# A graph-and-expert layer: padded rows, reordered loads, a wide first pass, and a scaling on ACT

### Which function is being tuned?

```python
x = x + gnn0(layernorm(x), edge_attr)   # messages summed by dst, / degree, update, gelu, layernorm
x = x + moe(layernorm(x))               # 8 experts, the best 2 for each node
x = x + gin(layernorm(x))               # sum of neighbours + (1 + eps) x, two products with batch norm
x = x + ffn(layernorm(x))               # weights merged from 8 task vectors, layernorm

# gnn0
msg = (node[head] + edge_attr) @ Wm.T + bm
agg = segment_sum(msg, tail) / maximum(deg, 1)
out = node + gelu(concat(node, agg) @ Wu.T + bu)

# gin
agg = segment_sum(x[src], dst)
h = (1 + eps) * x + agg
```

### What was edited?

Node rows come padded to 128 partitions, with a partition's tiles behind each other, in three loads; the expert rows in memory are padded likewise, so that a tile is one store and one gather instead of two. `w_upd` is loaded in two halves, behind the edge blocks of rounds 0 and 2. DVE's preparation of the edge tables is reordered, and its first 0/1 matrices no longer wait for the loop count. In the second count product the first pass takes eight banks (384 features wide in the split, five buffers) and the second four. ACT scales the bias, and the wait for GpSimd's iota stands at the first use.

```diff
+PASSES = ([[(f, q) for q in range(3) for f in (0, 1)], [(f, q) for q in range(3) for f in (2, 3)]],
+          [[(f, q) for q in range(3) for f in (0, 1)] + [(2, 0), (2, 1)], [(2, 2), (3, 0), (3, 1), (3, 2)]])
+PARTS_OF = ([(0, 256), (256, 256)], [(0, 384), (256, 256)])
+PART_SLOTS, LEAD = (8, 5), (5, 3)
...
             def load_x(to):
-                sp.dma_start(to[0:MAIN, :, :], x_rows[0:MAIN, :, :]).then_inc(x_in, 16)
-                sp.dma_start(to[MAIN:TP, :, :], x_rows[MAIN:TP, :, :]).then_inc(x_in, 16)
-
-            load_x(H)
+                for t in range(0, TILES, GROUP):
+                    sp.dma_start(to[:, t:min(t + GROUP, TILES), :], a["x"][:, t:min(t + GROUP, TILES), :]).then_inc(x_in, 16)
+
+            load_x(HR)
             sp.dma_start(w_msg, a["w_msg"]).then_inc(wmsg_in, 16)
-            sp.dma_start(w_upd, a["w_upd"]).then_inc(wupd_in, 16)
...
             for i in range(SIDE):
                 one_round(i)
+                if i == 0:
+                    sp.dma_start(w_upd[:, KT:2 * KT, :], a["w_upd"][:, KT:2 * KT, :]).then_inc(wupd_in, 16)
+                if i == 2:
+                    sp.dma_start(w_upd[:, 0:KT, :], a["w_upd"][:, 0:KT, :]).then_inc(wupd_in, 16)
...
-                for at, to in ((0, MAIN), (MAIN, TP)):
-                    sp.dma_start(by_pick(picked_rows)[t, at:to, :, :], H[at:to, t, :].unsqueeze(1).broadcast_to([to - at, 2, D]))\
-                      .then_inc(h1_stored, 16)
+                sp.dma_start(by_pick(picked_rows)[t], HR[:, t, :].unsqueeze(1).broadcast_to([P, 2, D])).then_inc(h1_stored, 16)
...
             for t in range(TILES):
-                for at, to in ((0, MAIN), (MAIN, TP)):
-                    sp.dma_start(back[t][at:to, :, :], by_pick(expert_rows)[t, at:to, :, :]).then_inc(gathered[t], 16)
+                sp.dma_start(back[t], by_pick(expert_rows)[t]).then_inc(gathered[t], 16)
...
             pl.wait_ge(side_copied, KT + 1 + TILES)
-            pl.wait_ge(degrees_known, 1)
-            for t in range(TILES + 1):
-                if t < TILES:
-                    if t >= 2:
-                        pl.wait_ge(own_ready, t - 1)
-                    pl.tensor_scalar(bias_part[t % 2], joint_b, has_edge[:, t:t + 1], None, ALU.mult).then_inc(bias_parts, 1)
-                if t >= 1:
-                    pl.wait_ge(bias_parts, t)
-                    pl.tensor_tensor(own[t - 1], own[t - 1], bias_part[(t - 1) % 2], ALU.add).then_inc(own_ready, 1)
+            for t in range(TILES):
+                pl.wait_ge(bias_parts, t + 1)
+                pl.tensor_tensor(own[t], own[t], bias_part[t % 2], ALU.add).then_inc(own_ready, 1)
...
+            ac.wait_ge(degrees_known, 1)
+            for t in range(TILES):
+                if t >= 2:
+                    ac.wait_ge(own_ready, t - 1)
+                nc.scalar.activation(bias_part[t % 2], joint_b, ACT.Copy, scale=has_edge[:, t:t + 1]).then_inc(bias_parts, 1)
...
-            for k in range(TILES + 5):
-                for t in (0, 1) if k == 0 else (k + 1,):
-                    if t < TILES:
-                        normalized(2, t, X[:, t, :], h2_ready)
+            for k in range(TILES + LEAD[1]):
+                if k == 0:
+                    normalized(2, 0, X[:, 0, :], h2_ready)
                 if k < TILES:
                     ac.wait_ge(h2_ready, k + 1)
                 split_half(1, k)
+                if k + 1 < TILES:
+                    normalized(2, k + 1, X[:, k + 1, :], h2_ready)
...
             hots(0, 0)
+            n_rounds = rounds(ve)
+            ve.reg_load(window[0], rng[1:2, 0:1])
+            place = Place(ve)
+            place.advance()
...
             def hots_of(g, ts):
 
                 n = len(ts)
+                if g == 0:
+                    ve.wait_ge(consts, 11)
...
             ve.wait_ge(rows_in, 16)
-            ve.wait_ge(consts, 11)
...
+                            part = part_view(flat, layer, r * TILES + s)
+                            for f, q in sorted(PASSES[layer][r]):
+                                c, w = SPANS[q]
+                                at = f * P - PARTS_OF[layer][r][0]
+                                opens = s == 0 and flat is hi_flat
+                                b = take((name, f, q)) if opens else bank((name, f, q))
+                                mm = nc.tensor.matmul(b[:, 0:w], part[:, at:at + P],
+                                                      AT3[:, s, c:c + w], start=opens, stop=False, skip_group_check=True)
...
-        "x": g["x"],
+        "x": np.pad(g["x"].reshape(TILES, TP, D).transpose(1, 0, 2), ((0, P - TP), (0, 0), (0, 0))),
```

More of the change, by code:

```diff
@@ L20 @@
 GROUP = 4
+X_LOADS = 3
 SLOTS = 3
@@ L51 @@
 PICKS = 2 * TILES
-PICK_ROWS = TP * (1 + PICKS)
+PICK_ROWS = P * (1 + PICKS)
 CHUNKS_MAX = EXPERTS + (2 * NODES - EXPERTS) // CHUNK
@@ L69, in psum_jobs @@
 def psum_jobs():
-    jobs = [("agg_in", 0, c, f) for c in range(NC3) for f in range(2)]
+    jobs = [("agg_in", f, q) for f, q in PASSES[0][0]]
     jobs += [("deg",), ("deg_T",)]
-    jobs += [("agg_in", 1, c, f) for c in range(NC3) for f in range(2)]
+    jobs += [("agg_in", f, q) for f, q in PASSES[0][1]]
     for t in range(TILES + LAG):
@@ L84, in psum_jobs @@
     jobs += [("rank", last - 1), ("router", last), ("rank", last), ("index", last - 1), ("index", last)]
-    jobs += [("gin", r, c, f) for r in range(2) for c in range(NC3) for f in range(2)]
+    jobs += [("gin", f, q) for r in range(2) for f, q in PASSES[1][r]]
     jobs += [("up", h, c) for h in range(8) for c in range(NC3)]
@@ L130, in gnn_ffn_kernel @@
         XR = sb("X", [P, TILES * D])
-        H = sb("H", [TP, TILES, D])
+        HR = sb("H", [P, TILES, D])
+        H = HR[0:TP, :, :]
         HT = sb("HT", [P, KT, NODES])
@@ L252, in gnn_ffn_kernel @@
         moe_o = [view(U, 1536 + s * SUB * D, P, SUB, D) for s in range(2)]
-        back = [view(U, t * 2 * D, TP, 2, D) if t < TILES - 1 else view(HTf, 0, TP, 2, D) for t in range(TILES)]
+        back = [view(U, t * 2 * D, P, 2, D) if t < TILES - 1 else view(HTf, 0, P, 2, D) for t in range(TILES)]
         w1 = view(W, 4096, P, KT, HID)
@@ L267, in gnn_ffn_kernel, with part_view @@
         ffn_hidden = view(U, 0, P, 2, NODES)
-        hi_half, lo_half = (v[:, :, :].rearrange("p a (b d) -> p (a b) d", b=2) for v in (hi, lo))
+        hi_flat, lo_flat = (v[:, :, :].rearrange("p a d -> p (a d)") for v in (hi, lo))
+        def part_view(flat, layer, k):
+            room, width = PARTS_OF[layer][0][1], PARTS_OF[layer][k // TILES][1]
+            at = k % PART_SLOTS[layer] * room
+            return flat[0:TP, at:at + width]
         psum = [ctx.enter_context(nc.psum_tensor(f"psum{b}", [P, 512], F32)) for b in range(BANKS)]
@@ L477, in tile, with slot_reader @@
             return ap[:, :, t * TP:(t + 1) * TP]
[L479 to L484, removed]
+        def slot_reader(layer, k):
+            if k >= PART_SLOTS[layer]:
+                return layer * 2 * TILES + k - PART_SLOTS[layer] + 1
+            return layer * 2 * TILES
         block = ctx.enter_context(nc.Block())
@@ L541, in _ @@
                 sp.wait_ge(counts_restored, 16)
-            load_x(X)
-            sp.dma_start(picked_rows[0:TP, :].rearrange("p (h d) -> p h d", h=2), zeros[0:TP, :].bitcast(F32).unsqueeze(1)
-                         .broadcast_to([TP, 2, D // 2])).then_inc(dummy_set, 16)
+            load_x(XR[:, :].rearrange("p (t d) -> p t d", t=TILES))
+            sp.dma_start(picked_rows[0:P, :].rearrange("p (h d) -> p h d", h=2), zeros[:, :].bitcast(F32).unsqueeze(1)
+                         .broadcast_to([P, 2, D // 2])).then_inc(dummy_set, 16)
+            sp.dma_start(expert_rows[P:PICK_ROWS, :].rearrange("(m p) d -> m p d", p=P)[:, TP:P, :].rearrange("m p (h d) -> m (p h) d", h=2),
+                         zeros[0:PICKS, :].bitcast(F32).unsqueeze(1).broadcast_to([PICKS, 2 * (P - TP), D // 2])).then_inc(pads_set, 16)
             def by_pick(rows):
-                return rows[TP:PICK_ROWS, :].rearrange("(k t p) d -> t p k d", k=2, t=TILES)
+                return rows[P:PICK_ROWS, :].rearrange("(k t p) d -> t p k d", k=2, t=TILES)
             def load_weights(s, e):
@@ L582, in _ @@
             sp.dma_start(w2, a["w2"]).then_inc(landed["w2"], 16)
-            full(sp, ("gin", 1, NC3 - 1, 1))
+            full(sp, ("gin", KT - 1, NC3 - 1))
             sp.dma_start(gfc1, a["gfc1"]).then_inc(landed["tv_w1"], 16)
@@ L628, in _ @@
                              pattern=[[1, TP]], channel_multiplier=-1).then_inc(consts, 1)
-            pl.iota(pick_row, pattern=[[TP, PICKS]], base=TP, channel_multiplier=1,
+            pl.iota(pick_row, pattern=[[P, PICKS]], base=P, channel_multiplier=1,
                     allow_small_or_imprecise_dtypes=True).then_inc(consts, 1)
@@ L661, in _ @@
             pl.wait_ge(rows_in, 16)
-            pl.wait_ge(x_in, 64)
+            pl.wait_ge(x_in, 32 * X_LOADS)
             for t in range(TILES):
@@ L778, in split_half @@
```

(140 more changed lines are left out.)

10 lines of the change are left out of this document (6 added, 4 removed).

### Where does the old version spend its time?

The page is one execution under the profiler, slowest core; times in us unless marked ns, Lnnn a source line. Parts: engine busy times, 40 slices in busy tenths (PEclk is TensorE's granted clock), DMA queues, the critical chain, the costliest instruction groups (busy, mean ns, idle before and its releaser), DMA issues.

```text
span 869.3 us, 14794 instructions
## 1 busy us (share of the span) xinstructions
PE 720.7 (83%) x5068; PEld 453.8 (52%) x5068; DVE 494.1 (57%) x1433; ACT 190.1 (22%) x355; POOL 234.9 (27%) x275
## 2 busy tenths in 40 slices
PE   2288999999978996886399992899999999698864
PEld 1155555555546783455355551788555555454421
DVE  6198997999889214986433334960232021611978
ACT  6012322111112100322011100431243121442103
POOL 3010010000004667421245532360000000210897
PEclk9599999999999999896599997899999999899788
DMA  8899998999997000324347765440600000400003
GB/s 216 292 347 373 370 363 324 381 391 408 363 350 196 10 1 1 95 71 132 125 147 240 245 212 151 122 195 30 262 0 1 0 1 0 197 1 1 0 1 118
DMA packets 31136, 146.29 MB, mean 168 GB/s; under 512 B 4130, under 2 KB 4380, under 8 KB 19795
## 3 DMA queue, kind: packets, MB, share of 16 engines
q1 hardware_dynamic: 27219, 132.71, 43.3%
q0 software_dynamic: 3840, 12.59, 3.8%
HBM read 131.05 MB, written 14.23 MB: 167 GB/s over the span
## 4 chain that ended last, share of the span: by engine, by line
PE 58%; DVE 15%; DMA 13%; POOL 6%; issue 4%; ACT 2%; POOLq 1%; SPq 0%; DVEq 0%; ACTq 0%
PE psum L1381 16%; PE psum L1432 7%; DMA X<-in_edge_attr 7%; PE psum L1515 6%; DMA spare<-in_edge_attr 5%; PE psum L1643 5%; PE psum L1654 4%; DVE late L1329 4%; PE psum L1421 4%; PE psum L1704 4%; PE psum L1437 2%; DVE ln_st L941 2%; POOL W L672 2%; DVE X L1273 1%; PE psum L1595 1%
## 5 line engine op out<-in xcount | busy, mean ns | idle before, releaser
L644 POOL TENSOR_TENSOR ln_rs<-ln_ve,small 125x1 f32<-125x1 f32 x60 | 45.0, 749 | 186.4 <-DVE ln_ve L943 184.6
L1432 PE MATMUL psum<-X 128*32 128x128 f32 x1728 | 61.8, 286 | 35.8 <-DMA X<-in_edge_attr 23.7
L1008 DVE TENSOR_SCALAR spare<-U,X 128x200 bf16<-128x200 f32 x328 | 83.5, 317 | 0.0
L1432 PEld LDWEIGHTS psum<-X 128*32 128x32 f32 x1728 | 46.9, 114 | 56.4 <-DMA X<-in_edge_attr 34.4
L1515 PE MATMUL psum<-AT,hi 125*128 125x500 f32 (+1 forms) x240 | 56.1, 369 | 21.3 <-ACT hi L784 17.8
L1381 PE MATMUL psum<-HT,W 128*128 128x417 f32 (+1 forms) x192 | 67.3, 512 | 0.0
L776 ACT ACTIVATE X<-psum 128x128 f32<-128x128 f32 x81 | 22.4, 277 | 193.2 <-PE psum L1432 193.2
L1381 PE MATMUL psum<-HT,late 128*128 128x417 f32 (+1 forms) x144 | 57.4, 555 | 3.2 <-DVE late L1329 2.2
L1515 PEld LDWEIGHTS psum<-AT,hi 125*128 125x128 f32 x240 | 41.4, 198 | 30.3 <-ACT hi L784 20.3
L1003 DVE TENSOR_TENSOR spare<-U 128x500 bf16<-128x500 f32 x82 | 55.6, 678 | 0.9 <-issue 0.9
L1515 PE MATMUL psum<-AT,lo 125*128 125x500 f32 (+1 forms) x240 | 54.6, 364 | 0.2 <-DVE lo L1066 0.2
(11 more groups left out here) (256 smaller groups left out, 1307.8 us busy)
## 6 DMA issues: line engine op xcount, KB each, us to landing
X<-in_edge_attr SPq DMA_DIRECT2D x54, 1024.0 KB, 6.3
spare<-in_edge_attr SPq DMA_DIRECT2D x27, 1024.0 KB, 6.5
picked_rows<-H SPq DMA_DIRECT2D x10, 448.0 KB
W<-in_moe_w SPq DMA_DIRECT2D x8, 512.0 KB, 7.3
W<-in_w SPq DMA_DIRECT2D x2, 2048.0 KB, 10.6
late<-in_tv_w SPq DMA_DIRECT2D x1, 4096.0 KB, 14.8
W<-in_tv_w SPq DMA_DIRECT2D x1, 4096.0 KB, 12.8
U<-expert_rows SPq DMA_DIRECT2D x9, 448.0 KB
```

What stands on the lines that cost most here:

```text
L644: pl.tensor_tensor(o, v, minus_half[0:v.shape[0], :], ALU.pow).then_inc(inv_std_ready, 1)
L1008: nc.vector.tensor_scalar(key_hot[s][:, j, :], iota_key, keys[s][:, j:j + 1], None, ALU.is_equal)
L1432: mm = nc.tensor.matmul(psum[s][HOT * f:HOT * (f + 1), 0:P], dst_hot[s][:, j, :], edge_rows[s][:, j * D + f * P:j * D + (f + 1) * P], star ...
```

### What were the times without the change?

| what | value |
|---|---|
| time, median of 3 runs | 878.88 us (875.17 to 883.96) |
| the profiled execution | 871.05 us, span 869.3 us |
| PE, DVE, POOL, ACT busy | 83%, 57%, 27%, 22% |
| mean granted clock of TensorE | 0.919 of full speed |
| chain that ended last | PE 58%, DVE 15%, DMA 13%, POOL 6% |

### What happened to the run time?

New time over old: 0.9693, so faster.

The changed kernel took 851.95 us (median of 4, 850.71 to 852.6) beside 880.61 us for the kernel before (875.17 to 883.96): a ratio of 0.9693, with a 95% interval of 0.9656 to 0.9729. That is 27 us faster by the ratio. The profiled execution of the changed kernel took 851.79 us, with a span of 849.9 us.

A forecast was written before the change was run, and what follows sets the result against it. Four places were taken to bear on the end, the rest untouched, with the loop already at 0.94 DMA share. Terms of 14, 8.5, 4 and 1 us sum to 27.5 us, from 878.9 to 851 us; range 841 to 863.

The forecast's parts named there:

- The loop: Edge loop: block 1 lands near 20 us, 18 us sooner; about 5.5 us paid back for 2 MB of weights; 14 us gained.
- The update stage: Update stage: scaling on ACT and the iota's wait at its use let DVE start at about 332 instead of 341 us: 8.5 us.
- The second count product: Second count product: wide pass fills time waiting for tiles, first split no longer waits for the second tile: 4 us.
- the gathers: Gathers of rows: one gather per tile instead of two, 1 us gained.
- The way to a slower result: Loop bound by bytes alone gives back early start; weights delay TensorE, wider splits stretch DVE's chain: about 884 us; chance 0.01.

### Why was the prediction right, and where its terms were off?

The forecast was 851 us with a range of 841 to 863 us; the measured time is 851.95 us. The main cause of the gain is the earlier start of the edge loop: with the new start alone (padded node rows, later weights, DVE's new order), put into the kernel before, the time was 861.4 instead of 878.1 us, a ratio of 0.9804, which is 17 us of the 27. With the node rows' old form and the weights in front put back into the changed kernel it took 866.2 us, which by the ratios is 9 to 12 us more; why this is less than 17 us stays open, and the intervals allow for it. The rest comes from the update stage and from the second count product; with either put back the changed kernel took 863.0 us. The mechanisms were right in the main. That the sum came out within 1 us is in part luck: two errors in the loop's term offset each other, and a loss at the end was not in the sum.

**The loop, forecast 14 us.** The forecast said that the node rows would be moved at the rate of the edge blocks, 364 GB/s instead of 182, that block 1 would land near 20 us instead of 37.8, and that part of the gain would be given back in a loop that the DMA engines nearly fill. The rate came true: from 12 to 18 us the changed kernel moves 424 GB/s, and with the node rows' old form put back 161 to 210 GB/s at the same full DMA share. Its sum does not come out, though: 18 us less the 5.5 us for the weights is 12.5, not 14, and for the other 1.5 us no working is given.

Block 1 landed at 24.5 us, later than forecast: 13.3 us gained, not 18. An estimate from the changed kernel's trace says why. Block 1's load was issued at 12.3 us, when 3.35 of the 6.15 MB up to and with it had moved; the other 2.8 MB at 424 GB/s would have landed it near 19 us. But 5.2 MB moved until 24.5 us, so some 2.4 MB of what was issued behind it, block 2 and half of `w_upd` above all (13.5 and 14.5 us), moved before it was complete.

The loop's end kept nearly all of the gain: it ends at 262.8 us, against 275.7 us in a second trace of the kernel before and 270.5 us in the first, whose loop moved 388 GB/s from 160 to 240 us, where all other traces have 354 to 371. So the loop gained 12.9 us by the second trace and 7.7 us by the first. With the start alone the traced loop gained 11.9 us on that second trace; of the 17 us by the times the rest lies in executions without a trace. Too much was given back on paper: the forecast took 5.5 us off for the 2 MB of weights that now move within the loop, as if the loop were bound by bytes. With those weights in front again the loop ended 2.5 to 4.8 us later rather than at the same time; in that one trace the bytes fit partly into time that the loop does not use.

**The update stage, forecast 8.5 us.** DVE began its update only when GpSimd had scaled and added ten biases and written a row of running numbers (the iota) behind them. With the scaling on ACT and the iota's wait at its use, GpSimd's last add ends at 315.7 instead of 340.5 us and the stage is 149.3 instead of 158.0 us. With both put back the wait of 8.77 us and the time came back (863.0 us, stage 159.7 us). Term and size were right; how much either of the two changes brings alone was not tried.

**The second count product, forecast 4 us, and the gathers, forecast 1 us.** The sum of 5 us was about right, 5.8 us by the traces, but its parts were not. The wide first pass, eight PSUM banks instead of six, adds no work and fills waits: TensorE's stretch from its first product to the next stage is 57.0 us (526.84 to 583.86) instead of 60.2 us, which is 3.2 us. ACT now splits the first tile's rows before it normalizes the second tile, and that brings 2.3 us: from DVE's first work on gathered rows to the first product are 5.7 us instead of 8.0. The one gather for a tile instead of two was mis-sized: from the first issue to DVE's first use are 3.8 us instead of 4.2, so 0.4 us, not 1. With the passes and ACT's order put back, and the gathers left single, the stage was 72.3 us, as before the change.

**Not forecast: about 2 us lost at the end.** From the first product behind the second count product to the end the changed kernel takes 266.0 us, the kernel before 263.8, with the same work. The windows view of before (first line) and of the changed kernel (second line), over the stretch in which TensorE turns the last product's tiles:

```profile
742.80:765.00 22.20, 15.13 (x71) 11.02 (x72) 18.01 (x46) 10.06 (x15) 7.97 (x20) 0.77 0.48 194
```

```profile
721.10:743.50 22.40, 15.96 (x63) 12.46 (x64) 16.82 (x43) 8.97 (x12) 7.46 (x18) 0.62 0.48 192
```

The clock that TensorE was granted is 0.77 of full speed in the first and 0.62 in the second, a mean over parts at 2.4 and at 1.2 GHz, and 32 transposes there take 3.76 and 5.43 us. That is not the only place. In a second trace of the changed kernel the transposes take 3.76 us again, and the last stage is still 1.7 us longer: there a product of 96 matmuls, which follows 67 us of work at full clock and a pause of 2.06 us in both kernels, takes longer than in the kernel before (first line: before; second line: changed, second trace):

```profile
674.78 33.82 PE psum L1704 x96
```

```profile
656.19 35.52 PE psum L1721 x96
```

In the first 5 us of it the granted clock is 1.00 before and 0.66 here. Each of the eight traces of a kernel with a part of the change in it has one of the two losses, the one with the second count product put back has both (its last stage is 267.7 us), and the two traces of the kernel before have neither. So one kernel loses its 1.7 us now in the one place, now in the other; what decides it was not found.

**The way to a slower result**, that an early start would be given back whole in a loop bound by bytes, did not occur: with the node rows' old form and the weights in front put back the loop ended at 276.7 us and not at 262.8.

### What carries over to other kernels?

Look at the rate and the share of the DMA engines together, stretch by stretch: here a full share at less than half of the rate seen elsewhere in the same run was a load in a bad form, and the loads behind it in the same queue paid for it: with that form alone put back, block 1 landed 7.9 us later. What the first step of a long loop needs goes first, and what it needs later goes behind it; it is worth trying even where the loop looks bound by bytes. A load issued just behind the awaited one may still hold it up, as the weights and block 2 seem to have done here. When one trace of a loop that loads set the pace of is compared with another, take a second trace of each: here two traces of one kernel differed by 5 us in that loop alone, nearly as much as one of the changes was worth.

### What did the runs show of the hardware?

The node rows' old load, 112 and 13 partitions in pieces of 2 KB that lie 250 KB apart for a partition, filled the DMA engines at 154 GB/s in the kernel before (12 to 18 us, share 1.09); padded, with up to four tiles of a partition behind each other, 424 GB/s. From 6 to 12 us, with the DMA engines not yet full, the two kernels move 246 and 298 GB/s. Whether the short pieces or the 13 partitions cost more was not tried.

The Trainium skill, on the page "DMA: Bandwidth & Descriptors" (section "Where 436 GB/s comes from"), puts the ceiling of the fabric at 435 GB/s and says that for loads from memory "the HBM side (~358) binds", though it calls a measurement of its own, 425 GB/s, near the rate of the fabric. The trace agrees with the ceiling and with that measurement, and not with the 358: with one core at work, loads from memory ran at 424 GB/s from 12 to 18 us and at 408 GB/s from 42 to 60 us.

Scaling a tile of 125x512 by a column took GpSimd 1.56 us and ACT 0.72 us. The add that stayed on GpSimd took about 1.3 us a tile in both kernels and sets the pace of that loop now; its last add ends at 315.7 us, before the first count product does at 319.8 us, so it costs nothing.
